# Column sums of the first phase in their own buffer, slots 12 and 13 summed on VectorE, two casts and the sides on ScalarE

**Trace summary.** One profiled execution on the slowest core, in us unless ns is written; L12 is line 12 of the kernel. 1 busy time (PEld: TensorE's weight loads), 2 busy tenths in 40 slices (PEclk: granted clock), 3 DMA queues, 4 the chain that ended last, 5 costly groups with the idle time before them and its releaser, 6 DMA issues.

```text
span 162.0 us, 2111 instructions
## 1 busy us (share of the span) xinstructions
PE 157.6 (97%) x797; PEld 125.1 (77%) x797; DVE 143.6 (89%) x160; ACT 120.7 (75%) x76; POOL 1.7 (1%) x9
## 2 busy tenths in 40 slices
PE   8799999999999999999999999999999999999993
PEld 2577688888888886888888888888888888788871
DVE  0559596999994999999999999999999999979992
ACT  3337698999999996989999999999595995400000
POOL 4000000000000000000000000000000000000000
PEclk9999999999999999999999999999999999999998
DMA  4999999999999996999999998799098800000000
GB/s 163 387 413 410 418 415 414 428 420 419 420 420 410 410 424 235 415 425 423 388 403 427 405 398 305 259 328 421 32 344 324 368 4 0 2 0 4 0 4 1
DMA packets 8955, 48.12 MB, mean 297 GB/s; under 512 B 1128, under 2 KB 1392, under 8 KB 4464
## 3 DMA queue, kind: packets, MB, share of 16 engines
q1 hardware_dynamic: 8504, 47.56, 73.5%
q10 hardware_dynamic: 440, 0.42, 0.8%
HBM read 47.97 MB, written 0.00 MB: 296 GB/s over the span
## 4 chain that ended last, share of the span: by engine, by line
DVE 33%; issue 18%; PE 1%; DVEq 0%
DVE psq_acc L602 12%; DVE x_cast L590 7%; DVE hidden L342 2%; DVE diff L338 2%; DVE black L339 2%; DVE psq_acc L354 2%; DVE hidden L344 1%; DVE psq_acc L358 1%; DVE diff L307 1%; DVE diff L311 1%; DVE hidden L313 1%; DVE hidden L315 1%; DVE psq L361 0%; DVE psq_acc L600 0%; PE bank L414 0%
## 5 line engine op out<-in xcount | busy, mean ns | idle before, releaser
L738 PE MATMUL bank<-x_cast,w_hi 128*128 128x512 f32 x320 | 100.2, 391 | 1.1 <-DVE x_cast L632 1.0
L738 PE MATMUL bank<-x_cast,w_lo 128*128 128x512 f32 x320 | 99.6, 389 | 0.0
L602 DVE SCALAR_TENSOR_TENSOR psq_acc<-raw,con,psq_acc 128x1024 f32<-128x1024 f32 x64 | 78.0, 1279 | 0.2 <-DMA raw<-x 0.2
L528 ACT ACTIVATE shared<-raw 128x4096 uint8<-128x4096 uint16 x20 | 72.3, 3617 | 0.2
L738 PEld LDWEIGHTS bank<-x_cast,w_hi 128*128 128x128 f32 x320 | 59.6, 188 | 15.6 <-issue 2.1
L738 PEld LDWEIGHTS bank<-x_cast,w_lo 128*128 128x128 f32 x320 | 60.1, 188 | 12.7
L535 ACT CAST x_cast<-raw 128x2048 fp32r<-128x2048 f32 x19 | 36.2, 1908 | 9.6 <-PE bank L738 6.8
L590 DVE CAST x_cast<-raw 128x2048 fp32r<-128x2048 f32 x16 | 19.5, 1221 | 0.8 <-DMA raw<-x 0.8
L582 DVE TENSOR_TENSOR w_lo<-raw,w_hi 128x1024 fp32r<-128x1024 f32 x8 | 9.8, 1221 | 4.9 <-ACT w_hi L519 4.9
L632 DVE CAST x_cast<-raw 128x1024 fp32r<-128x1024 f32 (+1 forms) x13 | 7.1, 567 | 7.7 <-DMA raw<-head 7.6
L574 ACT ACTIVATE shared<-bank,con 128x128 f32<-128x128 f32 x1 | 0.4, 367 | 17.7 <-PE bank L434 17.7
(11 more groups left out here) (54 smaller groups left out, 37.0 us busy)
## 6 DMA issues: line engine op xcount, KB each, us to landing
raw<-x SPq DMA_DIRECT2D x35, 1024.0 KB, 8.0
raw<-head SPq DMA_DIRECT2D x8, 512.0 KB, 8.6
raw<-w SPq DMA_DIRECT2D x8, 512.0 KB, 8.9
raw<-head SPq DMA_DIRECT2D x5, 256.0 KB, 5.2
side<-stm SPq DMA_DIRECT2D x1, 512.0 KB, 8.3
raw<-head SPq DMA_DIRECT2D x1, 384.0 KB, 3.9
raw<-head ACTq DMA_DIRECT2D x1, 256.0 KB, 4.1
con<-consts SPq DMA_DIRECT2D x1, 229.0 KB, 7.9
```

The lines of the kernel that those rows point to most:

```text
L528: nc.scalar.activation(low_bits[:, :, :], words.rearrange("p k (n h) -> p k n h", h=2)[:, :, :, 0], ACT.Copy, accum_out=low_sums[:, pair:p ...
L602: done = nc.vector.scalar_tensor_tensor(acc, x_raw[:, s % RING, kk], weight, acc, ALU.mult, ALU.add)
L738: return nc.tensor.matmul(bank[:, acc_bank(s // PER, m, b), :], (w_hi, w_lo)[part][:, tile_place(k), m * P:(m + 1) * P], x_cast[:, s % CAS ...
```

**Starting point.**

| what | before |
|---|---|
| time, median of 3 runs | 164.01 us |
| time of the profiled execution, and its span | 163.81 us, 162.0 us |
| granted TensorE clock, mean | 0.997 |
| TensorE busy | 157.6 us (97%) |
| VectorE busy | 143.6 us (89%) |
| ScalarE busy | 120.7 us (75%) |
| column sum on VectorE, one operation on 128x1024 | 1279 ns, 64 of them |
| cast of a slot on VectorE, on ScalarE | 1221 ns, 1908 ns |
| VectorE, the two operations on the sides (L324) | 0.76 us from 146.77 us |
| VectorE, idle ahead of the last column sum (L354) | 0.91 us, until 144.11 us |
| ScalarE, last low-bits check ends, VectorE's sum of them begins | 133.97 us, 136.55 us |

**Task.**

```python
wp = wfts @ ft_w.T + ft_b            # 1024 x 257
bp = bfts @ ft_w.T + ft_b
w, wpsqt = wp[:, :256], wp[:, 256:]
b, bpsqt = bp[:, :256], bp[:, 256:]
x = crelu(stm * concat([w, b]) + (1 - stm) * concat([b, w]))
x = crelu(x @ l1_w.T + l1_b)         # 512 -> 32
x = crelu(x @ l2_w.T + l2_b)         # 32 -> 32
x = x @ l3_w.T + l3_b                # 32 -> 1
return x + (wpsqt + bpsqt) * (stm - 0.5)
```

**Change tried.** The sums of phase 0 go to the storage of hidden0 (psq_first), those of phase 1 stay in psq_acc. The final sum of phase 0 moves from slot 20 to slot 25. The pair (12, 13) leaves TensorE, and VectorE sums both slots. The casts of slots 32 and 36 and the two operations on the sides go from VectorE to ScalarE. The flag is computed ahead of slot 39's column sum, and VectorE loads its value right behind it.

```diff
-ACT_CAST = {s for s in range(FIRST, SLOTS) if s % 2 == 1} | {24}
+ACT_CAST = {s for s in range(FIRST, SLOTS) if s % 2 == 1} | {24, 32, 36}
-PE_PAIRS = {3 * KS + 1: (0, 2), 15 * KS: (12,)}
+PE_PAIRS = {3 * KS + 1: (0, 2)}
+PSQ_SUM = 25
+        psq_first = hidden0.rearrange("p i n -> p (i n)").rearrange("p (k n) -> p k n", n=WIDE)
-        def dve_sides(dve):
+        def act_sides(act):
             for at in (0, BATCH):
-                nc.vector.tensor_scalar(side[:, at:at + UNIT], side[:, UNIT:BATCH], -1.0, 1.0,
-                                        ALU.mult, ALU.add).then_inc(sides_ready, 1)
+                nc.scalar.activation(side[:, at:at + UNIT], side[:, UNIT:BATCH], ACT.Identity, bias=ones[:, 0:1],
+                                     scale=-1.0).then_inc(sides_ready, 1)
+        def psq_sums(run):
+            return psq_first if run == 0 else psq_acc
...
             with act.If(general == 1):
...
+            act.wait_ge(ones_set, 4)
+            act.wait_ge(hidden0_ready[0], MT)
+            act_sides(act)
             act.wait_ge(y_done[0], 1)
...
-                    acc, weight = psq_acc[:, kk], con[...]
+                    acc, weight = psq_sums(s // PER)[:, kk], con[...]
...
-                if s == PER:
+                if s == PSQ_SUM:
                     dve.wait_ge(side_landed, 16)
-                    dve.wait_ge(psq_added, KS * psq_before(s))
+                    dve.wait_ge(psq_added, KS * psq_before(PER))
...
                     dve_psq_sum(dve, 0, 0)
+                    dve.wait_ge(psq_ready[0], 1)
...
-                if s == PER:
-                    dve.wait_ge(psq_ready[0], 1)
+                if s == SLOTS - 1:
+                    dve.wait_ge(flag_sum_ready, 1)
+                    nc.vector.tensor_scalar(flag[:, :], FLAG_AT, 1.0, None, ALU.min).then_inc(flag_ready, 1)
                 if s not in PE_PSQ:
                     wait_landed(dve, s)
                     add_psq(s)
+                if s == SLOTS - 1:
+                    dve.wait_ge(flag_ready, 1)
+                    general = dve.value_load(flag[0:1, 0:1], min_val=0, max_val=1)
...
-            dve.wait_ge(flag_sum_ready, 1)
-            nc.vector.tensor_scalar(flag[:, :], FLAG_AT, 1.0, None, ALU.min).then_inc(flag_ready, 1)
             dve_hidden1(dve, 0)
-            dve.wait_ge(flag_ready, 1)
-            general = dve.value_load(flag[0:1, 0:1], min_val=0, max_val=1)
             with dve.If(general == 1):
...
             dve_psq_sum(dve, 1, 1)
-            dve_sides(dve)
             dve.wait_ge(sides_ready, 2)
```

More of the change, by code:

```diff
@@ L344, in dve_mix_both, with dve_drain @@
             nc.vector.tensor_scalar(halves, halves, 0.0, 1.0, ALU.max, ALU.min).then_inc(hidden0_ready[1], 1)
-        def dve_drain(dve, phase, drained):
+        def psq_sums(run):
+            return psq_first if run == 0 else psq_acc
+        def dve_drain(dve, phase, drained, run):
             b = PSQ_BANKS[phase]
-            acc = psq_acc[:, 0].rearrange("p (b n) -> p b n", n=COLS)
+            acc = psq_sums(run)[:, 0].rearrange("p (b n) -> p b n", n=COLS)
             nc.vector.tensor_tensor(acc, bank[:, b:b + BLKS, :], acc, ALU.add).then_inc(drained, 1)
         def dve_psq_sum(dve, phase, run):
-            nc.vector.tensor_tensor(psq_acc[:, 0], psq_acc[:, 0], psq_acc[:, 1], ALU.add).then_inc(psq_step[run], 1)
+            acc = psq_sums(run)
+            nc.vector.tensor_tensor(acc[:, 0], acc[:, 0], acc[:, 1], ALU.add).then_inc(psq_step[run], 1)
             dve.wait_ge(psq_step[run], 1)
-            sides = psq_acc[:, 0].rearrange("p (b c n) -> p b c n", c=2, n=BLOCK)
-            total = psq_acc[:, 1, 0:UNIT].rearrange("p (b n) -> p b n", n=BLOCK)
+            sides = acc[:, 0].rearrange("p (b c n) -> p b c n", c=2, n=BLOCK)
+            total = acc[:, 1, 0:UNIT].rearrange("p (b n) -> p b n", n=BLOCK)
             nc.vector.scalar_tensor_tensor(total, sides[:, :, 0, :], psq_bias[:, 0:1], sides[:, :, 1, :],
@@ L361, in dve_psq_sum @@
             nc.vector.scalar_tensor_tensor(psq[:, :], side[:, phase * UNIT:(phase + 1) * UNIT], 0.5,
-                                           psq_acc[:, 1, 0:UNIT], ALU.subtract, ALU.mult).then_inc(psq_ready[run], 1)
+                                           acc[:, 1, 0:UNIT], ALU.subtract, ALU.mult).then_inc(psq_ready[run], 1)
         def dve_hidden1(dve, run):
@@ L571, in _ @@
                     act_black(act, 0, m, 0, BLKS, 2)
+                act.wait_ge(hidden0_ready[2], MT)
                 act.wait_ge(g_phase_done, 2)
+            act.wait_ge(ones_set, 4)
+            act.wait_ge(hidden0_ready[0], MT)
+            act_sides(act)
             act.wait_ge(y_done[0], 1)
@@ L595, in add_psq @@
                     before = KS * psq_before(s) + kk
-                    acc, weight = psq_acc[:, kk], con[:, C_WP + s % PER * KS + kk:C_WP + s % PER * KS + kk + 1]
+                    acc, weight = psq_sums(s // PER)[:, kk], con[:, C_WP + s % PER * KS + kk:C_WP + s % PER * KS + kk + 1]
                     if before >= KS:
@@ L660, in _ @@
                     dve.wait_ge(psq_added, KS * psq_before(s) - 1)
-                    dve_drain(dve, 0, psq_drained)
+                    dve_drain(dve, 0, psq_drained, 0)
                     dve.wait_ge(psq_drained, 1)
-                if s == PER:
+                if s == PSQ_SUM:
                     dve.wait_ge(side_landed, 16)
-                    dve.wait_ge(psq_added, KS * psq_before(s))
+                    dve.wait_ge(psq_added, KS * psq_before(PER))
                     dve.wait_ge(con_landed, 16)
@@ L705, in _ @@
                     dve.wait_ge(g_zeroed, (2 * MT + BLKS + 1) * (phase + 1))
-                    dve_drain(dve, phase, g_drained)
+                    dve_drain(dve, phase, g_drained, 2)
                     dve.wait_ge(g_drained, phase + 1)
```

**Predicted.** The prediction took TensorE to set the end, as long as VectorE keeps up. From 164.0 us it took 0.7 for the pair and added about 0.1 for small waits: 163.4 us, range 163.0 to 164.1.

**Effect.** The edit hardly moved the run time (-0.35%).

The changed kernel takes 163.61 us (median of 20 runs, 163.03 to 164.51), the kernel before in the same comparison 164.05 us (20 runs, 163.76 to 165.07). The ratio is 0.9965, 95% interval 0.9948 to 0.9982: faster by 0.35%, or about 0.6 us, between 0.3 and 0.9 us. The ratio compares all the runs with each other; the two medians alone are 0.44 us apart. The forecast was 163.4 us, 163.0 to 164.1.

What follows compares the result with a forecast made beforehand.

Steps and rivals of the forecast that it cites:

- TensorE sets the end: End of kernel: TensorE's last main product at 155.03 us, VectorE's last mix 0.06 us later, then a fixed tail.
- The pair costs 0.7 us: TensorE, 62.02 to 63.62 us: without the products of slots 12 and 13, everything behind slot 15 may start 0.7 us earlier.
- VectorE's idle time of 2.07 and 0.59 us absorbs part of the added 4.9 us: Phase 0: VectorE runs about 2.2 us later; slot 18's cast ends near 72.8 us, perhaps 0.1 to 0.3 us late.
- From slot 20 the casts have room: From slot 20, with the final sum out of the way, VectorE's casts have over 1 us of room.
- VectorE is level again by slot 38: Phase 1: two casts on ScalarE return 2.4 us; low-bits checks end near 136.8 us, so VectorE waits a few tenths.
- The sides and the gap come off VectorE: VectorE's end: sides (0.76 us) and part of the 0.91 us gap come off; the last mix begins near 154.4 us.
- The small waits add 0.1 us: Whole kernel: about 0.1 us added to the forecast time for small waits.
- The feared slower end: Slot 18: idle time absorbs nothing, cast ends near 75.5 us, TensorE waits 2.6 us, about 165.9 us; slower had chance 0.14.

**Why the time fell, and where the prediction was right or wrong.**

The main cause is TensorE's shorter work: eight products for the column of slots 12 and 13 took it 0.80 us, and the end follows TensorE as long as VectorE keeps up. With those products put back and every other part of the change kept, the kernel took 163.96 us, as before the change (ratio 0.9993, 0.9973 to 1.0013), although VectorE then sat idle for 3.01 us before the sum of the low-bits checks. VectorE's relief by itself gained nothing beyond that interval. It is the condition: with only the pair moved, the kernel took 165.69 us against 164.10 before, and with just two of the casts (slots 32 and 36) given back to VectorE the changed kernel took 164.17 us, so that no gain was left (ratio 1.0008, 0.9990 to 1.0026).

- **TensorE sets the end; a fixed tail follows the last mix.** It held for the changed kernel: the last product moved from 155.03 to 154.34 us, the last mix from 155.09 to 154.37 (forecast 154.4), and the profiled execution from 163.81 to 163.10. For the kernel before it was half the matter: its four mixes ran back to back, so VectorE arrived at the end together with TensorE, 0.06 us behind it. The tail is fixed: from the last mix to the end of the profiled execution it is 8.71 to 8.76 us in all six traces.
- **The pair costs 0.7 us.** It cost 0.80. The forecast counted from the pair's first product; the 0.1 us between the normal start of slot 15 and the pair's start belongs to it too, and two main products take 0.45 us elsewhere, not 0.47. The profiled execution of the changed kernel started 0.1 us later, so its end moved by 0.7. The Trainium skill, page "TensorE: Matmul & The Clock Gate", section "Part 3: Packing small matmuls — row/col tiling", says that products addressed to different 32-wide tiles of the array run concurrently, and gives a speedup of 2.38 for three column tiles. The trace agrees in kind: the pair's products use 32 of 128 columns each, and eight of them cost 0.80 us, where eight full products, estimated at the 0.227 us that lies between two of them, would take 1.81.
- **VectorE's idle time of 2.07 and 0.59 us absorbs part of the added 4.9 us, and the cast of slot 18 is just in time.** It absorbed more: the cast came 1.84 us later, not 2.2. Three small terms make up the difference: the four sums took 4.78 us up to the next instruction and not 4.9; VectorE came to them 0.10 us earlier; and where an idle time goes, the next instruction begins about 0.08 us before the one ahead of it has ended, at both places. The cast ended at 72.46 us, and slot 18 began at 72.91; the few tenths put in for waits were not needed.
- **From slot 20 the casts have room, since the final sum is out of the way.** This held: the cast of slot 20 ended at 78.38 us, 1.78 us early. With the sum back at slot 20, the cast ended at 81.66 us where TensorE was due at 80.16 in the changed kernel; the time was 164.81 us.
- **VectorE is level again by slot 38 and waits a few tenths for ScalarE's checks.** The size was off. VectorE was 0.55 us early (136.00 against 136.55), and the checks ended a little after the forecast, so the wait was 0.94 us. It cost nothing: the first mix still began 1.28 us earlier than before, and the sum of the checks was ready at 137.11 us, while TensorE took it up at 138.28. That TensorE depends on this sum the forecast did not have; with the casts of slots 32 and 36 on VectorE again, TensorE waited 0.25 us for it.
- **The sides and the gap come off VectorE, so the mixes follow TensorE.** This held, and all of the gap came off, not a part: the idle time of 0.91 us ahead of the last column sum is zero, and the last mix begins 0.03 us behind the last product. With the casts of slots 32 and 36 on VectorE again, the last mix began 0.46 us behind it.
- **The small waits add 0.1 us.** None showed in the trace of the change. The median fell by 0.44 us, less than the 0.7 us of the traces, and the forecast of 163.4 us was 0.2 us low. That it lies so near is in part luck: the trace came out 0.3 us below it, and the spread of the runs, which the forecast did not have, took the median to the other side. The runs spread from 163.03 to 164.51 us, eight of the twenty under 163.3. Why they spread more than before is open.
- **The feared slower end** (VectorE's idle time absorbs nothing, TensorE waits at slot 18) did not come. What came nearest is the pair moved alone, and there the wait was 1.43 us at slot 20, not at slot 18.

**What to carry to other kernels.**

When a chain of waits names one engine to the end, look whether another finishes at the same moment: here the chain named VectorE, and 3 us of freedom for VectorE bought nothing, because TensorE's last product ended 0.06 us ahead of VectorE's last mix. To gain from such a tie, shorten the one and make room on the other at the same time, and price both. Work moved to an engine with little idle time has to be followed slot by slot to the next deadline; a 2.8 us sum that stood in front of one cast decided the sign.

**What the runs showed of the hardware that was not expected.**

In the execution with the final sum back at slot 20, TensorE's first main products ran at half pace. Before them it had run nine bf16 products and sat idle for 0.53 us:

```profile
5.30 1.19 PE L749 MATMUL bank<-x_cast,w_hi 128*128 128x512 f32 x2 [0.53 <-DVE x_cast L643]
6.29 1.05 PE L749 MATMUL bank<-x_cast,w_lo 128*128 128x512 f32 x2
7.15 1.05 PE L749 MATMUL bank<-x_cast,w_hi 128*128 128x512 f32 x2
8.00 1.05 PE L749 MATMUL bank<-x_cast,w_lo 128*128 128x512 f32 x2
8.86 0.81 PE L749 MATMUL bank<-x_cast,w_hi 128*128 128x512 f32 x2
```

Two products are 0.86 us apart, 0.43 us each, against 0.227 us elsewhere, and TensorE came out of this stretch 0.9 us late. The trace notes the granted clock in entries with a start, a length and a level. They fit this: the first one, full clock (2.4 GHz), begins at 9.26 us, and from 9.28 us on the products are 0.23 us apart. The busy times by stretch (length, TensorE's busy time, granted clock, DMA share, GB/s) nevertheless give the full clock for all of it:

```profile
5.00:10.00 5.00, 4.70 (x13) 1.00 1.03 390
```

That 1.00 is no measurement: where a trace has no entry of the clock, as here ahead of 9.26 us, the view counts full clock, and so does the mean clock of a run. In such a stretch the spacing of the products has to be read.

All six traces agree. TensorE's first product is at 0.78 us in each, the products come 0.43 us apart up to the first entry and 0.23 us apart behind it, and the entry is at 3.50 us (the pair moved alone), 4.04 (before), 4.46 (the pair back on TensorE), 4.80 (the changed kernel), 6.50 (the two casts back) and 9.26 us (the final sum back at slot 20). The Trainium skill, page "TensorE: Matmul & The Clock Gate", section "Wait — 56ns, not 53.3ns?", gives 426.7 ns from start to start for products of 512 columns at 1.2 GHz. The spacing ahead of the first entry agrees with that figure in all six traces.

A late rise need not cost: the execution with the two casts back, full from 6.50 us, was at slot 16 by 65.52 us, the changed kernel by 65.65. Nor is every late start of this kind: with the pair moved alone the clock rose earliest, and TensorE lost its time waiting 0.84 us for a cast at 9.97 us. Whether the time of the rise makes the spread of the runs is not shown, as they left no traces.
